# Splitting six experts' weights earlier, reading the first tiles' waits from a table, and two parts of a copy in flight, in a gated cross-attention and mixture-of-experts kernel

## The chip, the cores and the metric

One core of a Trainium2 chip runs the whole program. The metric is the device time of one execution in microseconds (us); of the kernel before there are three runs.

## The reference

`x` is [4, 1024, 256] float32, 4096 tokens of width 256. The block first adds a gated cross-attention (16 heads of 16, keys and values from 154 context rows) to `x`, and then a gated feed-forward:

```
x = x + tanh(g_xattn) * attention(layernorm(x), ctx)
n = layernorm(x)
shared = (silu(n @ sw1) * (n @ sw2)) @ sw3              # sw1, sw2: 256 x 1024, sw3: 1024 x 256
scores = sigmoid(n @ router_w); top 2 of 16 by scores + expert_bias
routed = sum over the 2 experts e of  scores[e] * (silu(n @ rw1[e]) * (n @ rw2[e])) @ rw3[e]    # hidden 256
out = x + tanh(g_ffn) * (shared + routed)
```

With the given inputs (seed 0) the choice of experts is far from even. Of the 8192 (token, choice) pairs, expert 0 gets 3220 and expert 2 gets 3432; in tiles of 128 rows these are 26 and 27 of 69 tiles, and nine of the sixteen experts get no token at all. The kernel provides for 80 tiles, so eleven of them are padding here.

## The kernel before

**Stages.** The kernel is written for the five engines by hand, with semaphores. The first stage (attention, second layernorm, routing, up to about 376 us) isn't touched by the change except for where the tensor `x_sb` lies in SBUF. `x_sb` holds all 4096 rows of the residual, eight chunks of 512 rows (`NCH` = 8, `CH` = 512), each 1024 float32 words per partition.

**Three passes.** A float32 product is made from rounded parts: a tensor is split into a high part (ScalarE copies it to float32r) and a low part (VectorE subtracts the high part from the tensor), and `three_passes` (lines 1625 to 1627) multiplies high by high, high by low and low by high. The weights of the routed experts are split once for all tiles: `w12` holds the up weights `rw1` and `rw2` of all 16 experts (1024 words per partition for each expert), ScalarE writes `w12_hi` (line 1405) and VectorE `w12_lo` (line 1554), which lies in `w12`'s own place.

**The shared expert.** `run_chunks` runs `shared(c, i)` over the eight chunks. Each chunk has eight steps (`HT` = 8): TensorE makes 128 hidden columns (`h_done` counts them), ScalarE applies silu and later casts the product to its high part, VectorE multiplies and makes the low part, and TensorE adds the step's down product two steps later (`act_used`). `add_outputs(c)` on VectorE adds chunk c's result to `x_sb` (`y_added`), and SyncE's `store_base(c)` (line 1241) writes that chunk to the DRAM tensor `sums` (`base_stored`). During the same stage GpSimd scatters the normalized rows to their experts' slots (`place`, lines 1330 and 1332).

**The seam.** `w12_hi` lies over `shared_w` and what follows it, so all splits come after the shared expert's matmuls. `split_order` takes first the experts that lie only over the shared up weights, then the others, which need the shared down products to be over too. VectorE's last `add_outputs` stands after two of the sixteen low parts. TensorE waits for `w12_ready` = 16 before its first routed up product.

**SyncE's queue.** It is in order: after the last rows are scattered it loads two experts' up weights (those whose place the scattered rows had used), waits for the last `h_done`, stores chunk 6's base, loads tiles 0 and 1, the late down weights, then stores chunk 7's base, waits until all bases have landed, and loads `homes` (line 1272), for each of 80 x 128 slots the destination row and the gate, 8 bytes each.

**The routed tiles.** For each of 80 tiles TensorE turns the rows (line 1675), makes the up product, turns the hidden rows and makes the down product (line 1698). VectorE's `outputs` scales the result with the gate into one of four buffers `ys`, for which it waits until the tile four before has been stored. GpSimd's `store_tile` (line 1356) adds the buffer's rows into `sums` by an indirect DMA with accumulation, counted in `ys_stored[i]`. Two tiles of different experts can hold the same token, and two such additions must not be in flight together. So a tile always waits for the tile two before it. From tile 6 on it waits for the tile just before only if that is of another expert: `tile_wait` holds this, made by VectorE in `tiles_experts`. The first six tiles always wait for the tile before.

**The end.** SyncE waits until all real tiles have landed in `sums` (`all_landed`, line 1277) and copies `sums` to the output in eight parts of 512 KB (line 1283), each after the landing of the part before. The eleven padding tiles are added to rows behind the 4096 real ones in the meantime, and the kernel waits for them too.

Of the kernel before, what the change touches and what calls it, by code (L numbers as in the profile page):

```python
# [5 lines left out]
F32 = mybir.dt.float32  # L6
# [123 lines left out]
def flamingo_block(nc, x, ctx_in, g_xattn, g_ffn, wq, bq, wk, bk, wv, bv, wo, bo,  # L130
# [65 lines left out]

    x_sb = sbuf("x_sb", [P, NT, D])
    x_chunks = x_sb[:].rearrange("p (c t) d -> p c t d", t=CHUNK_TILES)

# [14 lines left out]

    shared_w = sbuf("shared_w", [P, KC * 2 * SH + HT * D])
# [859 lines left out]
    with ExitStack() as st:  # L1075
# [3 lines left out]
        def ps(name):  # L1079
# [18 lines left out]
        w12_hi = over("shared_w", 0, "w12_hi", [P, E, KC, 2 * RH], F32R)  # L1098
        assert place["act_all"] + 4 * 8 * CH == place["shared_w"] + 4 * E * KC * 2 * RH
# [32 lines left out]

        ys = [over("before", 0, "ys0", [P, D]), sb("ys1", [P, D])]
        ys += [over("x_sb", (i + 1) * D, f"ys{2 + i}", [P, D]) for i in range(YS - 2)]
# [17 lines left out]
        homes = over("x_sb", 0, "homes", [P, TILES, 2], I32)  # L1152
# [3 lines left out]
        rows = [w12[:, 0:EARLY].rearrange("p e c n -> p (e c n)").rearrange("p (i t d) -> p i t d", i=2, d=D)[:, i]  # L1156
# [8 lines left out]
        w12_loaded, w12_hi_ready = sem("w12_loaded"), sem("w12_hi_ready")  # L1165
# [23 lines left out]
        base_stored = sem("base_stored")  # L1189
        out_stored = sem("out_stored")  # L1190
# [21 lines left out]
        with nc.Block() as block:  # L1212
            @block.sync
            def _(sp):
# [6 lines left out]
                def load_w12(experts):  # L1221
                    for kc in range(KC):
                        for u, w in enumerate((rw1, rw2)):
                            sp.dma_start(w12[:, experts, kc, u * RH:(u + 1) * RH],
                                         w[experts, kc * P:(kc + 1) * P, :].rearrange("e p n -> p e n")
                                         ).then_inc(w12_loaded, 16)
# [7 lines left out]
                load_w12(slice(EARLY, E))  # L1234
# [39 lines left out]
                counts = [sp.value_load(all_landed[0:1, i:i + 1], min_val=16 * (TOPK * T // P // YS),  # L1274
                                        max_val=16 * (TILES // YS)) for i in range(YS)]
# [3 lines left out]
                for c in range(NCH):  # L1279
                    rows_ = slice(c * CH, (c + 1) * CH)  # L1280
                    if c:
                        sp.wait_ge(out_stored, 16 * c)
                    sp.dma_start(out_rows[rows_, :].rearrange("(p t) d -> p t d", p=P),
                                 sums[rows_, :].rearrange("(p t) d -> p t d", p=P)).then_inc(out_stored, 16)
                for i in range(YS):
                    sp.wait_ge(ys_stored[i], 16 * (TILES // YS))
                sp.wait_ge(out_stored, 16 * NCH)

            @block.gpsimd
            def _(pool):  # L1290
# [3 lines left out]
                def const(ins):  # L1294
# [11 lines left out]
                             base=0, channel_multiplier=0, **fl))  # L1306
# [61 lines left out]
            def _(act):  # L1368
# [70 lines left out]
            def _(dve):  # L1439
# [47 lines left out]
                def tiles_experts():  # L1487
# [12 lines left out]
                    v.tensor_scalar(all_landed[:], tile_f[:, 0:YS], 16.0, None, ALU.mult).then_inc(tiles_ready, 1)  # L1500
# [37 lines left out]

                def add_outputs(c):
# [34 lines left out]
                def outputs(t, i):  # L1574
# [4 lines left out]
                    else:  # L1579
                        dve.wait_ge(ys_stored[i], (t - i) * (16 // YS))  # L1580
# [188 lines left out]
```

## Time and profile before

| | |
|---|---|
| runs | 915.01, 918.13, 919.17 us, median 918.13 |
| the profiled execution | 916.7 us |
| its span, first to last instruction | 915.0 us |
| mean granted clock of TensorE | 0.946 of full speed |
| TensorE busy | 803.4 us (88%) |
| VectorE, ScalarE, GpSimd busy | 498.7, 351.5, 321.0 us |

The shared stage ends at about 653 us, the first routed up product starts at 672, the last real tile has landed at 878 and the span ends at 915. In the rows further down, times are microseconds from the start of the span. In a row of a timeline the first number is the start, the second the duration, and a bracket at the end gives how long the engine was idle before, with what released it. "SPq" is SyncE's instruction queue, where DMAs are issued; xN is a count of instructions merged into one row.

### The profile page before, as it was taken

The page shows a single profiled execution, that of the slowest core. Times are in us where ns is not written, and L with a number is a line of the kernel's source. Part 1 is how long each engine was busy: PE and PEld are TensorE (multiplying, and loading weights), DVE is VectorE, ACT ScalarE, POOL GpSimd, SP SyncE. Part 2 cuts the span into 40 slices and gives each one's busy share as a digit, 9 for nine tenths or more (in the row PEclk, how much of TensorE's full clock was granted, in tenths as well). Part 3 has the DMA queues.
Part 4 walks back from the last instruction along what each step waited for, and adds up shares of the span by engine and source line. Part 5 has one row for each costly group of instructions (what it writes and reads, how often), then busy time and mean ns, then how long its engine had stood idle before and what let it go on. Part 6 is the DMA issues. An engine that isn't in the chain of part 4 may idle for free.

```text
span 915.0 us, 14603 instructions
## 1 busy us (share of the span) xinstructions
PE 803.4 (88%) x4180; PEld 615.4 (67%) x4181; DVE 498.7 (55%) x1291; ACT 351.5 (38%) x676; POOL 321.0 (35%) x339
## 2 busy tenths in 40 slices
PE   3785999999998875699999999999569999999981
PEld 2552666666665543488888888888547888888870
DVE  2582767767766432385334334433765666666641
ACT  2223665665665662223233233332722222222220
POOL 3001012112111020127676275265004665654454
PEclk9795999999999987799999999999879999999996
DMA  8863637737637310665422312312544665665566
GB/s 145 235 192 108 197 104 208 220 105 207 197 105 256 106 47 32 232 209 164 115 66 84 103 50 77 103 69 77 165 32 77 103 103 92 101 100 89 94 139 154
DMA packets 106870, 115.74 MB, mean 126 GB/s; under 512 B 35037, under 2 KB 85581, under 8 KB 106701
## 3 DMA queue, kind: packets, MB, share of 16 engines
q1 hardware_dynamic: 73624, 85.15, 32.0%
q0 software_dynamic: 16640, 18.95, 12.5%
q10 hardware_dynamic: 16565, 11.12, 4.5%
q8 instruction: 21, 0.34, 0.2%
q14 instruction: 20, 0.16, 0.1%
HBM read 61.67 MB, written 57.41 MB: 130 GB/s over the span
## 4 chain that ended last, share of the span: by engine, by line
PE 42%; DVE 7%; DMA 5%; issue 2%; ACT 2%; POOLq 1%; DVEq 0%; POOL 0%; ACTq 0%
PE bank L1625 11%; PE bank L1626 11%; PE bank L1627 11%; PE bank L1698 6%; DMA sums<-ys,tile_home 5%; DVE w_lo L1554 2%; PE bank L1675 2%; PE bank L1691 1%; DVE x_sb L1544 1%; DVE act_s L1517 1%; ACT act_hi L1393 1%; ACT act_s L1391 1%; DVE act_lo L1520 1%; DMA xT<-xn2T_cols 0%; POOLq L1346 0%
## 5 line engine op out<-in xcount | busy, mean ns | idle before, releaser
L1356 POOL DMA_INDIRECT sums<-ys,tile_home x80 | 124.5, 1556 | 149.3 <-DVE ys L1582 97.4
L861 DVE TENSOR_REDUCE mx<-S 128x2 f32<-128x308 f32 x256 | 107.6, 472 | 44.5 <-PE S L1036 43.2
L1625 PE MATMUL bank<-xT_hi,s_hi 128*128 128x512 f32 x256 | 100.7, 393 | 1.6 <-DVE act_s L1517 1.2
L1517 DVE TENSOR_TENSOR act_s<-act_s,bank 128x512 f32<-128x512 f32 x64 | 44.1, 688 | 104.4 <-ACT act_s L1391 104.3
L1626 PE MATMUL bank<-xT_lo,s_hi 128*128 128x512 f32 x256 | 100.4, 392 | 0.0
L1627 PE MATMUL bank<-xT_hi,s_lo 128*128 128x512 f32 x256 | 99.6, 389 | 0.0
L693 ACT ACTIVATE probs<-S 128x512 f32<-128x512 f32 x160 | 89.9, 601 | 15.4 <-PE S L1048 8.2
L1330 POOL DMA_INDIRECT slots_x<-w,idx x64 | 67.7, 1058 | 70.8 <-DMA w<-xn_rows 49.3
L1625 PE MATMUL bank<-w_hi,xsT_hi 128*128 x160 | 70.9, 443 | 20.1 <-DVE xsT_lo L1561 20.1
L1391 ACT ACTIVATE act_s<-bank 128x512 f32<-128x512 f32 x64 | 38.2, 597 | 123.2 <-PE bank L1627 123.2
L1698 PE MATMUL bank<-w,hidT 128*128 x320 | 82.5, 380 | 0.4 <-issue 0.4
L1036 PE MATMUL S<-k_st,q_st 96*128 96x308 f32 x256 | 74.3, 373 | 6.4 <-DMA q_st<-query_rows 6.0
L1625 PE MATMUL bank<-s_hi,act_hi 128*128 128x256 f32 x256 | 72.8, 284 | 2.4 <-DVE x_sb L1544 2.4
L1332 POOL DMA_INDIRECT slot_home<-home_now,idx x64 | 65.6, 1026 | 21.4 <-issue 21.4
L1626 PE MATMUL bank<-s_lo,act_hi 128*128 128x256 f32 x256 | 72.5, 283 | 0.0
L1627 PE MATMUL bank<-s_hi,act_lo 128*128 128x256 f32 x256 | 72.5, 283 | 0.0
L1416 ACT CAST xsT_hi<-bank 128x256 fp32r<-128x256 f32 x80 | 29.7, 372 | 109.3 <-PE bank L1675 109.3
L1520 DVE TENSOR_TENSOR act_lo<-act_s,act_hi 128x512 fp32r<-128x512 f32 x64 | 44.4, 694 | 44.0 <-ACT act_hi L1393 44.0
L1048 PE MATMUL S<-q_st,k_st 98*128 98x512 f32 x128 | 58.2, 511 | 9.3 <-DVE mx L861 9.3
L1393 ACT CAST act_hi<-act_s 128x512 fp32r<-128x512 f32 x64 | 39.8, 622 | 62.9 <-DVE act_s L1517 62.9
L1627 PE MATMUL bank<-w_hi,xsT_lo 128*128 x160 | 63.5, 397 | 0.0
L1626 PE MATMUL bank<-w_lo,xsT_hi 128*128 x160 | 63.1, 395 | 0.0
(176 smaller groups left out, 1573.2 us busy)
## 6 DMA issues: line engine op xcount, KB each, us to landing
q_st<-query_rows SPq DMA_DIRECT2D x48, 256.0 KB, 4.3
slots_x<-zeros SPq DMA_DIRECT2D x40, 256.0 KB, 4.4
xs<-slots_x ACTq DMA_DIRECT2D x78, 128.0 KB
w<-in_L_ffn_routed_w_dram SPq DMA_DIRECT2D x4, 1792.0 KB, 16.9
x_sb<-in_x_dram SPq DMA_DIRECT2D x8, 512.0 KB, 5.5
query_rows<-qh SPq DMA_DIRECT2D x16, 256.0 KB, 2.0
query_rows<-ql SPq DMA_DIRECT2D x16, 256.0 KB, 2.0
xn_rows<-xn2c SPq DMA_DIRECT2D x8, 512.0 KB, 5.4
```

The costliest lines, as they stand in the source:

```text
L693: s.activation(probs[:, g % 2, i, :], bank(q, "ST", u)[:], ACT.Exp, scale=SCALE).then_inc(probs_ready, 1)
L861: v.reduce_max(mx[:, t, :, p], bank(q, kind, u)[:, 0:2 * SK].rearrange("p (k i) -> p i k", i=2), AX).then_inc(sa_read, 1)
L1036: mm(bank(q, kind, u)[:, 0:2 * SK], q_st[chunk % 3][0:ROWS, p, t * P:(t + 1) * P], k_st[chunk // 2 % 2][0:ROWS, keys_of(p)[2]], start=True ...
L1048: last = mm(into, keys[:, first:first + 2 * P - 1:2], q_st[q % 3][:, p, :], start=True, stop=True)
L1330: pool.indirect_dma_start(out=x_rows, out_offset=at_slot, in_=rows[i][:, t, :], in_offset=None).then_inc(rows_placed[i], 16)
L1332: pool.indirect_dma_start(out=slot_home, out_offset=at_slot, in_=home_now[i][:, t, k, :], in_offset=None).then_inc(rows_placed[i], 16)
L1356: pool.indirect_dma_start(out=sums, out_offset=bass.IndirectOffsetOnAxis(ap=tile_home[i][:], axis=0), in_=ys[i][:], in_offset=None, comput ...
L1520: v.tensor_tensor(act_lo[m % 4][:], act_s[m % 4][:], act_hi[m % 4][:].bitcast(F32), ALU.subtract).then_inc(act_ready, 1)
L1625: mm(out_, lhs_hi, rhs_hi, start=start, stop=False)
L1626: mm(out_, lhs_hi, rhs_lo, start=False, stop=False)
L1627: return mm(out_, lhs_lo, rhs_hi, start=False, stop=stop)
L1698: last = mm(bank[6 + i][:, 0:D], hidT[i][:, r, :], w3[:, bass.ds(e, 1), r, :].rearrange("p o n -> p (o n)"), start=r == 0, stop=r == NR - 1)
```

## The change

Three things are changed.

First, the splits. `x_sb` now lies directly before `shared_w`, and `w12_hi` begins at `x_sb`: the high part of expert e (0 to 7) lies on chunk e's rows of `x_sb`, experts 8 to 13 on the shared weights, and 14 and 15 on the start of the shared up weights' high parts. Experts 0 to 5 (`PRE` = 6) are split inside the last shared chunk, one in each of its steps 2 to 7, once the bases of chunks 0 to 5 have landed. Expert 6 follows after chunk 6's base, then 8 to 11, 14, 15, 12, 13, and last expert 7, for which ScalarE waits until chunk 7's base has landed (`last_stored` = 32). VectorE's last `add_outputs` comes after seven low parts. The rows to be scattered now use the place of experts 14 and 15, so these two are loaded late. SyncE no longer waits for the last `h_done` before chunk 6's base and tiles 0 and 1, and it loads `homes` ahead of storing chunk 7's base. `homes` and two of the `ys` buffers move from `x_sb` to the place of the shared up weights' high parts.

Second, the waits of the first tiles. Tiles 1 to 5 read `tile_wait` as all later tiles do. So that no wait can be for zero, each `ys_stored` starts at 16, counted up by four small DMAs (`ticks`), and every value compared with it is 16 higher.

Third, the copy at the end uses two semaphores, and a part waits for the part two before it.

```diff
-        w12_hi = over("shared_w", 0, "w12_hi", [P, E, KC, 2 * RH], F32R)
+        w12_hi = over("x_sb", 0, "w12_hi", [P, E, KC, 2 * RH], F32R)
...
-        up_only = [e for e in range(E) if e * expert_words < KC * 2 * SH
-                   or 0 <= e * expert_words - (KC * 2 * SH + HT * D) < KC * 2 * SH]
-        split_order = up_only + [e for e in range(E) if e not in up_only]
+        PRE = NCH - 2
+        up_words, down_words = KC * 2 * SH // expert_words, HT * D // expert_words
+        up_only = [e for e in range(NCH, E) if not up_words <= e - NCH < up_words + down_words]
+        split_order = list(range(NCH - 1)) + up_only + [e for e in range(NCH, E) if e not in up_only] + [NCH - 1]
...
@@ SyncE
-                load_w12(slice(EARLY, E))
+                load_w12(slice(0, E - EARLY), w12_loaded)
...
-                    sp.dma_start(sums_t[:, c], x_chunks[:, c]).then_inc(base_stored, 16)
+                    sp.dma_start(sums_t[:, c], x_chunks[:, c]).then_inc(base_stored if c < PRE else last_stored, 16)
...
-                load_w12(slice(0, EARLY))
-                sp.wait_ge(h_done, HT * NCH)
+                load_w12(slice(E - EARLY, E), w12_late_loaded)
                 store_base(NCH - 2)
...
                 load_w3(slice(LATE, E))
-                store_base(NCH - 1)
-                sp.wait_ge(base_stored, 16 * NCH)
                 sp.dma_start(homes[:], slot_home.rearrange("(t p) o -> p t o", p=P), allow_slow_non_contiguous=True
                              ).then_inc(homes_loaded, 16)
+                store_base(NCH - 1)
...
-                    if c:
-                        sp.wait_ge(out_stored, 16 * c)
+                    if c >= 2:
+                        sp.wait_ge(out_stored[c % 2], 16 * (c // 2))
@@ GpSimd
-                    first = isinstance(t, int) and t < YS + 2
-                    if not first:
-                        prior = pool.value_load(tile_wait[0:1, bass.ds(t, 1)], min_val=16, max_val=16 * (TILES // YS))
+                    if not isinstance(t, int) or t >= 1:
+                        prior = pool.value_load(tile_wait[0:1, bass.ds(t, 1)], min_val=16, max_val=16 * (TILES // YS) + 16)
                     pool.wait_ge(home_ready, t + 1)
                     pool.wait_ge(ys_ready, t + 1)
-                    if first and t >= 1:
-                        pool.wait_ge(ys_stored[(t - 1) % YS], 16 * ((t - 1) // YS + 1))
-                    if not first:
-                        pool.wait_ge(ys_stored[(i - 2) % YS], (t - 2 - (i - 2) % YS) * (16 // YS) + 16)
+                    if not isinstance(t, int) or t >= 2:
+                        pool.wait_ge(ys_stored[(i - 2) % YS], (t - 2 - (i - 2) % YS) * (16 // YS) + 32)
                         pool.sem_inc(pool_holds, 1)
+                    if not isinstance(t, int) or t >= 1:
                         pool.wait_ge(ys_stored[(i - 1) % YS], prior)
...
+                for i in range(YS):
+                    pool.dma_start(ticks[i:i + 1, :], ident[0:1, 0:QUAD]).then_inc(ys_stored[i], 16)
+                for i in range(YS):
+                    pool.wait_ge(ys_stored[i], 16)
                 pool.wait_ge(tiles_ready, 2)
                 pool.wait_ge(homes_loaded, 16)
-                pool.wait_ge(base_stored, 16 * NCH)
+                pool.wait_ge(base_stored, 16 * PRE)
+                pool.wait_ge(last_stored, 32)
@@ ScalarE
+                def high_w12(e):
+                    s.copy(w12_hi[:, e], w12[:, e]).then_inc(w12_hi_ready, 1)
...  in shared(c, i), after the step's cast to act_hi
+                        if isinstance(c, int) and c == NCH - 1 and m >= HT - PRE:
+                            if m == HT - PRE:
+                                act.wait_ge(w12_loaded, 16 * 2 * KC)
+                                act.wait_ge(base_stored, 16 * PRE)
+                            high_w12(m - (HT - PRE))
...
-                act.wait_ge(w12_loaded, 16 * 4 * KC)
+                act.wait_ge(last_stored, 16)
+                high_w12(NCH - 2)
                 act.wait_ge(h_done, NCH * HT)
-                for n, e in enumerate(split_order):
-                    if n == len(up_only):
+                act.wait_ge(w12_late_loaded, 16 * 2 * KC)
+                for e in split_order[NCH - 1:]:
+                    if e == up_words + NCH:
                         act.wait_ge(act_used, NCH * HT)
-                    s.copy(w12_hi[:, e], w12[:, e]).then_inc(w12_hi_ready, 1)
+                    if e == NCH - 1:
+                        act.wait_ge(last_stored, 32)
+                    high_w12(e)
@@ VectorE
...  in shared(c, i), after the step's act_lo
+                        if isinstance(c, int) and c == NCH - 1 and m >= HT - PRE:
+                            low_w12(m - (HT - PRE))
...
-                for n, e in enumerate(split_order):
-                    if n == 2:
-                        add_outputs(NCH - 1)
-                    dve.wait_ge(w12_hi_ready, n + 1)
-                    v.tensor_tensor(w12_lo[:, e], w12[:, e], w12_hi[:, e].bitcast(F32), ALU.subtract
-                                    ).then_inc(w12_ready, 1)
+                low_w12(PRE)
+                add_outputs(NCH - 1)
+                for n in range(PRE + 1, E):
+                    low_w12(n)
```

`low_w12(n)` waits for the n-th high part and makes the low part of that expert.

## Rows read from the trace of the kernel before

**Rows 1.** The page: the chain of waits, shares of the whole span by engine.

```profile
PE 42%; DVE 7%; DMA 5%; issue 2%; ACT 2%; POOLq 1%; DVEq 0%; POOL 0%; ACTq 0%
```

**Rows 2.** Sums by stretch, the seam: busy us of five engines, clock, DMA share, GB/s.

```profile
653.00:672.00 19.00, 1.09 (x4) 0.71 (x4) 18.89 (x21) 13.10 (x16) 0.00 (x0) 0.56 0.81 146
```

**Rows 3.** Chain of waits, in order of time, the seam: start, us, what.

```profile
651.40 2.36 DVE w_lo L1554 x2
653.76 1.57 DVE x_sb L1544 x4
655.33 15.89 DVE w_lo L1554 x14
...
672.27 0.79 PE bank L1625
```

**Rows 4.** Instructions on the weights' parts: duration in ns, min/median/max, first and last start.

```profile
L1554 DVE TENSOR_TENSOR w_lo<-w,w_hi x16: 1215/1222/1226, 651.4 to 670.0; 128x1024 fp32r<-128x1024 f32 x16
L1405 ACT CAST w_hi<-w x16: 1040/1041/1046, 650.3 to 664.5; 128x1024 fp32r<-128x1024 f32 x16
```

**Rows 5.** Timeline of ScalarE and VectorE, steps 6 and 7 of the last shared chunk.

```profile
645.61 0.62 ACT L1393 CAST act_hi<-act_s 128x512 fp32r<-128x512 f32 x1 [0.76 <-DVE act_s L1517]
648.44 0.60 ACT L1391 ACTIVATE act_s<-bank 128x512 f32<-128x512 f32 x1 [2.21 <-PE bank L1627]
...
649.07 0.69 DVE L1517 TENSOR_TENSOR act_s<-act_s,bank 128x512 f32<-128x512 f32 x1 [2.11 <-ACT act_s L1391]
```

**Rows 6.** Timeline of SyncE's queue, at the seam and at the end.

```profile
614.50 0.32 SPq L1241 DMA_DIRECT2D sums<-x_sb  x1
635.98 1.92 SPq L1224 DMA_DIRECT2D w<-in_L_ffn_routed_w_dram  x4
...
650.13 1.10 SPq L1230 DMA_DIRECT2D w<-in_L_ffn_routed_w_dram  x2
655.36 0.34 SPq L1241 DMA_DIRECT2D sums<-x_sb  x1
661.51 0.37 SPq L1272 DMA_DIRECT2D homes<-slot_home  x1
...
878.27 31.88 SPq L1283 DMA_DIRECT2D out_dram<-sums  x8
```

**Rows 7.** Timeline of TensorE, down products of tiles 9, 11 and 19.

```profile
703.61 1.03 PE L1698 MATMUL bank<-w,hidT 128*128 x4
...
711.46 1.03 PE L1698 MATMUL bank<-w,hidT 128*128 x4
...
732.98 1.03 PE L1698 MATMUL bank<-w,hidT 128*128 x4
```

**Rows 8.** Timeline of GpSimd, scatter-adds of tiles 0, 1, 6, 26 and 79.

```profile
681.59 1.61 POOL L1356 DMA_INDIRECT sums<-ys,tile_home  x1 [47.23 <-DVE ys L1582]
686.19 1.59 POOL L1356 DMA_INDIRECT sums<-ys,tile_home  x1 [2.99 <-DVE ys L1582]
...
706.80 1.56 POOL L1356 DMA_INDIRECT sums<-ys,tile_home  x1 [0.33 <-issue]
...
756.81 1.56 POOL L1356 DMA_INDIRECT sums<-ys,tile_home  x1 [3.05 <-DVE ys L1582]
...
906.64 1.55 POOL L1356 DMA_INDIRECT sums<-ys,tile_home  x1 [1.81 <-DMA sums<-ys,tile_home]
```

**Rows 9.** SyncE's waits from 870 us on: in total, times, longest.

```profile
SPq L1283 <- DMA out_dram<-sums: 27.7, 7, 4.5
```

**Rows 10.** DMA from 845 to 916: packets, MB, share of engines; issues, landing us.

```profile
q1 hardware_dynamic: 256, 4.19, 17.9%
...
out_dram<-sums SPq DMA_DIRECT2D x8, 512.0 KB, 4.3
```

**Rows 11.** DMA issues of 600-700, 706-833 and 878-915, median us to landing.

```profile
homes<-slot_home SPq DMA_DIRECT2D x1, 80.0 KB, 7.5
...
sums<-ys,tile_home POOLq DMA_INDIRECT x51, 3.9
...
sums<-ys,tile_home POOLq DMA_INDIRECT x11, 4.3
```

More of the change, by code:

```diff
@@ L213, in flamingo_block @@
     tg = sbuf("tg", [P, 2])
+    x_sb = sbuf("x_sb", [P, NT, D])
+    x_chunks = x_sb[:].rearrange("p (c t) d -> p c t d", t=CHUNK_TILES)
     shared_w = sbuf("shared_w", [P, KC * 2 * SH + HT * D])
@@ L1097, in flamingo_block @@
         w12_lo = over("w12", 0, "w12_lo", [P, E, KC, 2 * RH], F32R)
-        w12_hi = over("shared_w", 0, "w12_hi", [P, E, KC, 2 * RH], F32R)
-        assert place["act_all"] + 4 * 8 * CH == place["shared_w"] + 4 * E * KC * 2 * RH
+        w12_hi = over("x_sb", 0, "w12_hi", [P, E, KC, 2 * RH], F32R)
         expert_words = KC * 2 * RH
-        up_only = [e for e in range(E) if e * expert_words < KC * 2 * SH
-                   or 0 <= e * expert_words - (KC * 2 * SH + HT * D) < KC * 2 * SH]
-        split_order = up_only + [e for e in range(E) if e not in up_only]
+        assert expert_words == CHUNK_TILES * D and place["shared_w"] == place["x_sb"] + 4 * NT * D
+        assert place["shared_hi"] == place["shared_w"] + 4 * (KC * 2 * SH + HT * D)
+        PRE = NCH - 2
+        up_words, down_words = KC * 2 * SH // expert_words, HT * D // expert_words
+        up_only = [e for e in range(NCH, E) if not up_words <= e - NCH < up_words + down_words]
+        split_order = list(range(NCH - 1)) + up_only + [e for e in range(NCH, E) if e not in up_only] + [NCH - 1]
+        assert E - NCH - up_words - down_words <= up_words
         LATE = E - 4 * KC * CH // (NR * D)
@@ L1131, in flamingo_block @@
         hid = [sb(f"hid{i}", [P, D]) for i in range(2)]
+        ticks = nc.dram_tensor("ticks", [YS, QUAD], F32, kind="Internal").ap()
         ys = [over("before", 0, "ys0", [P, D]), sb("ys1", [P, D])]
-        ys += [over("x_sb", (i + 1) * D, f"ys{2 + i}", [P, D]) for i in range(YS - 2)]
+        ys += [over("shared_hi", KC * SH + (i + 1) * D, f"ys{2 + i}", [P, D]) for i in range(YS - 2)]
         xsT_hi, xsT_lo = ([over("hot", (2 * part + i) * D, f"{name}{i}", [P, KC, P], F32R) for i in range(2)]
@@ L1151, in flamingo_block @@
         home_now = [sb(f"home_now{i}", [P, CHUNK_TILES, TOPK, 2], I32) for i in range(2)]
-        homes = over("x_sb", 0, "homes", [P, TILES, 2], I32)
+        homes = over("shared_hi", KC * SH, "homes", [P, TILES, 2], I32)
         tile_home = [sb(f"tile_home{i}", [P, 1], I32) for i in range(YS)]
         EARLY = 2 * CHUNK_TILES * D // (KC * 2 * RH)
-        rows = [w12[:, 0:EARLY].rearrange("p e c n -> p (e c n)").rearrange("p (i t d) -> p i t d", i=2, d=D)[:, i]
+        rows = [w12[:, E - EARLY:E].rearrange("p e c n -> p (e c n)").rearrange("p (i t d) -> p i t d", i=2, d=D)[:, i]
                 for i in range(2)]
@@ L1188, in flamingo_block @@
         ys_stored = [sem(f"ys_stored{i}") for i in range(YS)]
-        base_stored = sem("base_stored")
-        out_stored = sem("out_stored")
+        base_stored, last_stored = sem("base_stored"), sem("last_stored")
+        out_stored = [sem(f"out_stored{i}") for i in range(2)]
         IOTAS = 7
@@ L1219, in _, with load_w12 @@
                                  ).then_inc(rows_loaded[i], 16)
-                def load_w12(experts):
+                def load_w12(experts, done):
                     for kc in range(KC):
@@ L1225, in load_w12 @@
                                          w[experts, kc * P:(kc + 1) * P, :].rearrange("e p n -> p e n")
-                                         ).then_inc(w12_loaded, 16)
+                                         ).then_inc(done, 16)
                 def load_w3(experts):
@@ L1269, in _ @@
                 load_w3(slice(LATE, E))
-                store_base(NCH - 1)
-                sp.wait_ge(base_stored, 16 * NCH)
                 sp.dma_start(homes[:], slot_home.rearrange("(t p) o -> p t o", p=P), allow_slow_non_contiguous=True
                              ).then_inc(homes_loaded, 16)
-                counts = [sp.value_load(all_landed[0:1, i:i + 1], min_val=16 * (TOPK * T // P // YS),
-                                        max_val=16 * (TILES // YS)) for i in range(YS)]
+                store_base(NCH - 1)
+                counts = [sp.value_load(all_landed[0:1, i:i + 1], min_val=16 * (TOPK * T // P // YS) + 16,
+                                        max_val=16 * (TILES // YS) + 16) for i in range(YS)]
                 for i in range(YS):
@@ L1280, in _ @@
                     rows_ = slice(c * CH, (c + 1) * CH)
-                    if c:
-                        sp.wait_ge(out_stored, 16 * c)
+                    if c >= 2:
+                        sp.wait_ge(out_stored[c % 2], 16 * (c // 2))
                     sp.dma_start(out_rows[rows_, :].rearrange("(p t) d -> p t d", p=P),
-                                 sums[rows_, :].rearrange("(p t) d -> p t d", p=P)).then_inc(out_stored, 16)
+                                 sums[rows_, :].rearrange("(p t) d -> p t d", p=P)).then_inc(out_stored[c % 2], 16)
                 for i in range(YS):
-                    sp.wait_ge(ys_stored[i], 16 * (TILES // YS))
-                sp.wait_ge(out_stored, 16 * NCH)
+                    sp.wait_ge(ys_stored[i], 16 * (TILES // YS) + 16)
+                for i in range(2):
+                    sp.wait_ge(out_stored[i], 16 * (NCH // 2))
             @block.gpsimd
@@ L1305, in _ @@
                 const(g.iota(landed[:].rearrange("p (n i) -> p n i", i=YS), pattern=[[16, TILES // YS + 1], [0, YS]],
-                             base=0, channel_multiplier=0, **fl))
+                             base=16, channel_multiplier=0, **fl))
                 const(g.memset(ones[:], 1.0))
@@ L1499, in tiles_experts @@
                     then(v.reduce_sum(tile_f[:, 0:YS], same[:].rearrange("p (n i) -> p i n", i=YS), AX))
-                    v.tensor_scalar(all_landed[:], tile_f[:, 0:YS], 16.0, None, ALU.mult).then_inc(tiles_ready, 1)
+                    v.tensor_scalar(all_landed[:], tile_f[:, 0:YS], 16.0, 16.0, ALU.mult, ALU.add).then_inc(tiles_ready, 1)
                 dve.wait_ge(iotas_done, IOTAS)
@@ L1537, in shared, with low_w12 @@
                                 tiles_experts()
+                def low_w12(n):
+                    e = split_order[n]
+                    dve.wait_ge(w12_hi_ready, n + 1)
+                    v.tensor_tensor(w12_lo[:, e], w12[:, e], w12_hi[:, e].bitcast(F32), ALU.subtract
+                                    ).then_inc(w12_ready, 1)
                 def add_outputs(c):
@@ L1579, in outputs @@
                     else:
[L1580 removed]
+                        dve.wait_ge(ys_stored[i], (t - i) * (16 // YS) + 16)
                     v.tensor_copy(tile_home[i][:], homes[:, bass.ds(t, 1), 0]).then_inc(home_ready, 1)
```

4 lines of the change are left out of this document (1 added, 3 removed).

## The prediction

> **What bounds the kernel now.** I read the chain of waits first, to see what the end hangs on, then the sums by stage, then each engine's timeline at the three places that the diff touches. The chain over the whole span is TensorE's own matmuls, with scatter-adds of results into sums at its end [rows 1]. The change edits no matmul, so it can only gain where TensorE stands still or where the end waits for a DMA. There are three such places.
>
> *The seam between the shared and the routed experts.* In the 19 us from 653 to 672 TensorE is busy for 1.09 us, VectorE for 18.89 [rows 2]. The chain shows why: from 651.40 VectorE makes two low halves of the up weights (2.36), adds the last chunk's outputs (1.57), makes fourteen more (15.89), and only then turns to the first tile; the first routed matmul starts at 672.27 [rows 3]. ScalarE's high halves are cheaper (1041 ns each against 1222) [rows 4] and finish first. So the seam is VectorE's queue, at 15.89/14 = 1.135 us a piece back to back.
>
> *The first tiles.* GpSimd sends tiles 1 to 5 out one at a time, each after the landing of the one before; the first two starts are at 681.59 and 686.19, 4.6 us apart [rows 8], while TensorE makes a tile in 2.69 us (tiles 11 to 19, 711.46 to 732.98 [rows 7]). With four result buffers the backlog reaches TensorE at tile 10: down products start at 703.61 (tile 9) and 711.46 (tile 11) [rows 7]. Two steps at 2.69 would be 5.38; they took 7.85, so 2.47 us are lost.
>
> *The tail.* SyncE copies sums to the output in eight parts of 512 KB from 878.27 on, when the last real tile has landed; the part before is waited for each time, 27.7 us over seven waits, 3.96 each [rows 6, 9]. The eight issues span 31.88 us, so a part takes (31.88 - 0.49)/7 = 4.5 us, and the last, issued at 909.7, lands some 4.3 later, 35.7 after the copy began [rows 6, 10]. Meanwhile eleven padding tiles (69 to 79) still go through, the last sent at 906.64 [rows 8].
>
> **The change part by part.**
>
> *1. Six experts' splits go into the last shared chunk.* This works only if both engines have room there. In a step of 4.18 us ScalarE ends its cast at 645.61 + 0.62 = 646.23 and next starts at 648.44; a high half of 1.04 ends at 647.27, 1.17 before that. VectorE can then run its low half of 1.22 to about 648.5, before its next product at 649.07 [rows 4, 5]. The margin is 0.6 us, six times. TensorE waits for none of it while the margin holds. If it were gone, each step would lose the overrun, at most 1.22 - 0.6 = 0.6, 3.6 us for six; I take nothing. The new waits ahead of ScalarE's first early split are on the fourteen early experts' load (long landed) and on the bases of chunks 0 to 5; the last of these is stored at 614.50 [rows 6], and the first early split comes near 630.
>
> After the last shared cast, before: 16 low halves. After: the sixth early one (its high half is the last step's), expert 6's, then the outputs, then nine: 11. Five fewer at 1.135 = **5.7 us**. The outputs end at about 655.3 either way, nine pieces end at 665.5, and with the 1.05 us that now lie between the last piece (671.22) and the first matmul (the first tiles' low halves among them), TensorE starts at 666.6 instead of 672.27 [rows 3]. Its clock starts from the same low level in both, as it still idles for 10 us (mean 0.56 of the 2.4 GHz level in that stretch now [rows 2]).
>
> *2. The last piece gets a new wait.* Expert 7's high half now lies on chunk 7's rows of x_sb, so ScalarE must wait until the base of chunk 7 has landed in sums. Behind that wait stand its loads of tiles 2 and 3 and the casts of tiles 0 and 1. On SyncE's queue that store stands behind more than now: the load of homes (80 rows of 8 bytes per partition, 10,240 pieces) moves ahead of it. Now the base store is issued at 655.36 and has landed by 661.51, when homes is issued, which waits for it; ahead of it in the queue are 2 MB of late down weights. Homes takes 7.5 us by itself [rows 6, 11]. After: chunk 6's base and tiles 0 and 1 leave at about 638, behind the late up weights of 635.98, so the down weights are issued at the last shared product of TensorE, the 648.44 of ScalarE's start, instead of 650.13 [rows 5, 6]. They end some 3 us sooner (1.7 of issue, and 0.77 MB no longer just ahead of them), homes' own data takes some 4.5 of its 7.5 us (its issue and receipt, some 3 us, overlap), and the base lands near 661.5 - 3 + 4.5 = 663. VectorE wants expert 7 at 665.5 - 1.1 = 664.4, so ScalarE must have it by 663.4. Below: no delay. Above: all 7.5 us of homes behind the old landing, 661.5 - 1.7 + 7.5 = 667.3, 3.9 us late. I take 0 (the sum says 0.4 us to spare), and keep 3.9 for the range.
>
> *3. First tiles' waits from the table.* It drops the wait for the tile before where both are of one expert. By the inputs, expert 0 gets 3,220 (token, choice) pairs, 26 tiles. The trace agrees: after tile 5 the next start that waits for a landing in full is tile 26's at 756.81, idle 3.05, where tile 6's idle was 0.33 [rows 8]. So tiles 1 to 5 lose the wait and go two at a time, as tiles 6 to 25 do, beside which TensorE keeps 2.69. Gain **2.5 us**; bounds 0 (the backlog forms anyway) and 2.5 (all of it). The added value_load is one more short instruction in a queue that idles 3 us between tiles.
>
> *4. Four small DMAs (ticks) and the shifted counts.* GpSimd issues them after its last scatter, in the 47.23 us that it now idles before tile 0's addition [rows 8]: nothing. Were that cover gone, four issues of up to 1.6 us, 6 us.
>
> *5. Two parts of the copy in flight.* A part's 4.5 us is mostly not data: in the last 71 us SyncE's queue holds the sixteen engines for 17.9%, 12.7 us for eight parts, 1.6 us each [rows 10]. Alone, the copy would go from 35.7 us to four pairs of 4.5 to 6, some 21. But the end then belongs to the padding tiles: the last is sent 28.4 us after the copy starts and lands 4.3 later, at +32.7 [rows 6, 8, 11]. So the copy alone gives at most 35.7 - 32.7 = **3.0 us**. The stores react as well: they land in 3.9 us in the middle of the stage and in 4.3 beside the copy [rows 11]. With two parts in flight they are hit harder for 21 us and not at all later. If interference is spread as bytes are, the total stays. Low bound of the gain: 0 (five pairs each 0.6 us later, 3.0). High bound: ten intervals at 2.5, as from tile 6 to tile 26 (706.80 to 756.81, 20 of them [rows 8]), end at +0.4 + 25.0 + 3.9 = 29.3, gain 6.4. I take 3.0, the value of unchanged stores.
>
> The Trainium skill speaks against this part: its page "SBUF — State Buffer", section "Can I just issue two DMAs to hit both halves?", reports that two DMAs at once ran only 6% faster than one and in effect serialize. By that the copy's 35.7 would become 33.7 and part 5 would give 2.0. The trace's 1.6 us of packets in a 4.5 us period speaks for more, as what overlaps here is the latency.
>
> **Sum.** Profiled execution: 916.7 us, span 915.0, 1.7 around it. Less 5.7, 2.5 and 3.0 = 11.2: 905.5, span 903.8. It was 1.4 below the median 918.13 of the runs; from the median the same 11.2 give **906.9**, so 907.
>
> **The rivals.**
>
> *A. The base behind homes holds the seam.* For: packets of one queue, 10,240 of them, ahead of a store that TensorE now indirectly waits for; margin 0.4 us. Against: the down weights start sooner. Price 1 to 3.9 us, time 908 to 911.
>
> *B. The copy gives nothing.* The padding stores, hit by two parts at once, end as late as the copy did, or the two parts serialize. For: landings that are already 0.4 longer beside one part. Against: 1.6 of 4.5 us. Time 907 + 3 = 910. (By the Trainium skill's 6%, on the page named above, it would be 908.)
>
> *C. The tail gives all.* The stores, freed after 20 us, close up to 2.5 us. Time 907 - 3.4 = 903.6.
>
> *D. The pairs don't form at the start*, because expert 0 is not that large or stores collide: 907 + 2.5 = 909.5.
>
> *E. Slower.* Same place as A: the 8-byte packets share the engines with the late weights and stretch. The gain of 11.2 is eaten once the base lands at 663.4 + 11.2 = 674.6, and the kernel is slower by 0.5% once it lands at 679.2. That needs homes to take 7.5 + 16 us. For it: nothing but its packet count. At a landing of 680 the time is 907 + 16.6 = 923.6.
>
> **How the numbers follow.** Forecast 0.50, A 0.16, B 0.14, C 0.10, D 0.06, E 0.04. Half a percent (4.6 us, about what a measurement of this kernel can tell from no change) lies at 913.5. A with B and D together (3.9 + 3 + 2.5 = 9.4 lost) gives 916, so some 0.06 of them falls within; with the rest of E's lighter cases I say faster 0.89, same 0.08, slower 0.03. The range holds C's end and A with part of B: 902.5 to 912.
>
> **What would show it.** Right: TensorE's first routed up product at 666 to 667; w_lo x5 or x6 before 651; down products 2.69 us apart through tile 11; GpSimd's tiles 1 to 5 with gaps below 3 us; the wait list with SyncE's copy waits under 15 us in all; the end of the span at a scatter-add, not at a copy. Wrong: ScalarE idle before its last w_hi with the base store as releaser; gaps in TensorE's last shared chunk; scatter landings above 5 us at the median in the tail.

## The result

| | before | after |
|---|---|---|
| median of 20 runs | 918.17 us | 914.37 us |
| lowest and highest | 914.79 to 923.31 | 910.70 to 917.39 |
| span of the profiled execution | 915.0 us | 913.4 us |

The ratio of after to before is 0.9964 (95% interval 0.9950 to 0.9978), that is 3.3 us faster, between 2.0 and 4.6. Forecast were 11.2 us and a time of 907.0 (902.5 to 912.0). The time lies outside the range, and the gain is a third of the forecast.

To find where the rest went, I cut both traces at the same events: the start of ScalarE's last shared silu, TensorE's first routed up product, the down products of tiles 0 and 11, the first part of the copy, GpSimd's last addition, the end of the span. The first column is the first stage and seven and a half shared chunks, which the change hardly touches; over all profiled executions of this study it runs from 645.5 to 651.8 us, and these 1.7 us are chance.

| us | until last silu | seam, to first up product | to tile 0's down product | tiles 0 to 11 | tile 11 to the copy | copy to last addition | last addition to end |
|---|---|---|---|---|---|---|---|
| before | 648.44 | 23.83 | 6.80 | 32.39 | 166.81 | 28.37 | 8.36 |
| after | 650.17 | 18.59 | 7.96 | 29.98 | 168.32 | 30.19 | 8.19 |
| change | +1.73 | -5.24 | +1.16 | -2.41 | +1.51 | +1.82 | -0.17 |

Without the first column these add up to 3.3 us, as the runs have it.

**The seam after.** The chain of waits, in order of time (start, us, what), where [rows 3] stood before:

```profile
652.05 1.05 ACT w_hi L1390
653.12 2.36 DVE w_lo L1562 x2
655.49 1.58 DVE x_sb L1570 x4
657.08 8.34 DMA sums<-x_sb
665.45 1.05 ACT w_hi L1390
666.52 1.23 DVE w_lo L1562
667.75 0.68 DVE xsT_lo L1584 x2
668.43 0.34 issue
668.76 0.79 PE bank L1648
```

The chain no longer runs through VectorE's fourteen pieces. It runs through the store of chunk 7's base, 8.34 us long, and then ScalarE's last high part and VectorE's last low part. The timelines of the two engines:

```profile
665.45 1.04 ACT L1390 CAST w_hi<-w 128x1024 fp32r<-128x1024 f32 x1 [3.83 <-DMA sums<-x_sb]
...
666.52 1.23 DVE L1562 TENSOR_TENSOR w_lo<-w,w_hi 128x1024 fp32r<-128x1024 f32 x1 [0.39 <-ACT w_hi L1390]
```

ScalarE waited 3.83 us for the store, but VectorE was only just done with the others and idled for 0.39 us, so the new wait costs 0.4 us and no more. The timeline of SyncE's queue shows what the store stood behind (compare [rows 6]):

```profile
650.16 1.00 SPq L1233 DMA_DIRECT2D w<-in_L_ffn_routed_w_dram  x2
651.21 1.52 SPq L1272 DMA_DIRECT2D homes<-slot_home  x1
657.08 5.30 SPq L1244 DMA_DIRECT2D sums<-x_sb  x1
...
875.02 16.84 SPq L1284 DMA_DIRECT2D out_dram<-sums  x8
```

The load of homes took 13.3 us to land (7.5 alone, [rows 11]), and even the issue of the base store took 5.3 us instead of 0.34. In the last row the eight parts of the copy are issued within 16.84 us instead of 31.88.

**The clock after the seam.** Sums by stretch, the granted clock third from the end, where 1.00 is the 2.4 GHz level and 0.50 the 1.2 GHz level. First the kernel before, then after:

```profile
672.00:675.00 3.00, 2.73 (x7) 2.06 (x8) 0.00 (x0) 0.00 (x0) 0.00 (x0) 0.50 0.02 5
...
676.00:679.00 3.00, 3.00 (x18) 2.43 (x17) 1.67 (x5) 1.13 (x3) 0.00 (x0) 1.00 0.22 64
```

```profile
668.00:674.00 6.00, 5.24 (x13) 4.12 (x14) 1.26 (x4) 0.76 (x2) 0.00 (x0) 0.50 0.10 25
...
675.00:679.00 4.00, 4.00 (x23) 3.33 (x22) 2.39 (x7) 1.22 (x4) 0.00 (x0) 1.00 0.12 33
```

In both the clock is at half when the routed products begin. Before, it is back at full 3.6 us after the first of them, after the change 6.1 us.

**The last shared chunk after.** Timeline of ScalarE and of VectorE, steps 6 and 7 (compare [rows 5]):

```profile
647.87 1.05 ACT L1390 CAST w_hi<-w 128x1024 fp32r<-128x1024 f32 x1
650.17 0.60 ACT L1400 ACTIVATE act_s<-bank 128x512 f32<-128x512 f32 x1 [1.25 <-PE bank L1650]
...
648.95 1.22 DVE L1562 TENSOR_TENSOR w_lo<-w,w_hi 128x1024 fp32r<-128x1024 f32 x1 [0.26 <-ACT w_hi L1390]
650.80 0.69 DVE L1535 TENSOR_TENSOR act_s<-act_s,bank 128x512 f32<-128x512 f32 x1 [0.63 <-ACT act_s L1400]
```

ScalarE is idle for 1.25 us and VectorE for 0.63 us before their next work, the margins that the prediction had worked out; the steps are still 4.18 us long.

**The tail after.** Timeline of GpSimd, tiles 69 and 79 (the last was at 906.64 in [rows 8]):

```profile
875.44 1.56 POOL L1356 DMA_INDIRECT sums<-ys,tile_home  x1 [3.05 <-DVE ys L1605]
...
905.21 1.55 POOL L1356 DMA_INDIRECT sums<-ys,tile_home  x1 [0.72 <-issue]
```

SyncE's waits from 600 us on (total, times, longest):

```profile
SPq L1287 <- DMA sums<-ys,tile_home: 17.2, 1, 17.2
SPq L1284 <- DMA out_dram<-sums: 12.6, 6, 3.0
...
SPq L1215 <- PEq L1215: 3.9, 1, 3.9
```

The copy's own waits fell from 27.7 to 12.6 us, as meant. But SyncE then waits 17.2 us for the padding tiles' additions, and after these have landed another 3.9 us in the last line of the block (L1215), where all engines meet. The instructions of that line show whom it waits for. First the kernel before, then after: duration in ns, and start:

```profile
L1212 POOLq DRAIN  x1: 8335/8335/8335, 906.4 to 906.4; - x1
L1212 SPq DRAIN  x1: 13/13/13, 913.7 to 913.7; - x1
```

```profile
L1215 POOLq DRAIN  x1: 8224/8224/8224, 905.0 to 905.0; - x1
L1215 SPq DRAIN  x1: 13/13/13, 909.5 to 909.5; - x1
```

Each engine's queue ends the block with a drain instruction, and GpSimd's takes 8.3 us. In the kernel before it ran to 914.8, and SyncE, done with the whole copy, arrived at 913.7 and waited for it; the other three engines' drains were over by 899.4. The copy wasn't the end of the kernel before. This could have been read before: the chain's last piece was GpSimd's queue at L1212, and SyncE's wait list had this at the same line:

```profile
SPq L1212 <- PEq L1212: 1.2, 1, 1.2
```

The list names TensorE's queue, but that engine's drain had been over since 896.4, so the wait was for another: GpSimd.

### The profile page after: what moved, and what is told of

Its sections match the earlier page's. It is cut to its first block, busy times and chain, and to the rows that moved or that the text cites. A ratio compares the mean times of both kernels' runs of the same rounds, so it can differ in the third digit from the quotient of the medians.

```text
span 913.4 us, 14629 instructions
## 1 busy us (share of the span) xinstructions
PE 806.8 (88%) x4180; PEld 617.6 (68%) x4181; DVE 499.2 (55%) x1291; ACT 351.9 (39%) x676; POOL 322.5 (35%) x343
## 3 DMA queue, kind: packets, MB, share of 16 engines
q1 hardware_dynamic: 73624, 85.15, 32.4%
## 4 chain that ended last, share of the span: by engine, by line
PE 39%; DMA 9%; DVE 5%; issue 2%; ACT 2%; POOLq 1%; DVEq 0%; POOL 0%; ACTq 0%
PE bank L1648 11%; PE bank L1649 10%; PE bank L1650 10%; DMA sums<-ys,tile_home 7%; PE bank L1721 5%; DVE x_sb L1570 1%; PE bank L1698 1%; PE bank L1714 1%; DVE act_s L1535 1%; DMA sums<-x_sb 1%; ACT act_hi L1402 1%; ACT act_s L1400 1%; DVE act_lo L1538 1%; POOLq L1347 0%; DMA xT<-xn2T_cols 0%
```

## The experiments

**Only the copy, on the kernel before.**

```diff
-                    if c:
-                        sp.wait_ge(out_stored, 16 * c)
+                    if c >= 2:
+                        sp.wait_ge(out_stored[c % 2], 16 * (c // 2))
```

> The kernel before, with nothing changed but the copy at the end: two parts in flight. Theory 1 (GpSimd sets the end): in the trace of before GpSimd's drain after its last scatter-add runs to 914.8, behind SyncE's last landing at 913.5, so a faster copy gives nothing, and two parts at once slow the padding tiles' additions: from the copy's start to the last addition's start 30 to 31 us instead of 28.4, the time 1 to 2 us longer than before. Rival (the prediction's): the copy sets the end, the time is 3 us shorter.

Measured: ratio 1.0057 (1.0034 to 1.0080), 5.2 us slower, median 922.49 against 916.70 of the runs beside it. From the copy's start to the last addition 32.67 us instead of 28.37, then 7.93 to the end. SyncE's waits:

```profile
SPq L1286 <- DMA sums<-ys,tile_home: 19.9, 1, 19.9
SPq L1283 <- DMA out_dram<-sums: 12.3, 6, 3.0
SPq L1212 <- PEq L1212: 3.8, 1, 3.8
```

The rival falls: a faster copy, 12.3 instead of 27.7 us of waits, gives a slower kernel. The loss is larger than the 1 to 2 us expected. The tail of this execution explains 3.9 of it (40.60 against 36.73); tiles 0 to 11 took 33.86 instead of 32.39, which this edit doesn't reach (the four executions with the old waits range from 32.4 to 33.9 there).

**The copy put back, in the changed kernel.** The same lines the other way.

> The changed kernel with its copy put back to one part at a time. Theory 1: 1 to 2 us faster than the changed kernel (about 5 us faster than before), with 28 to 29 us from the copy's start to the last addition's start. Rival: 3 us slower than the changed kernel, level with before.

Measured: ratio to before 0.9939 (0.9916 to 0.9961), median 910.38. The changed kernel has 0.9964, so without its third part it is 2.3 us faster by the middle values; the two intervals overlap, and the sign rests as much on the experiment before and on the tail's length. From the copy to the last addition 28.78 us. Over all executions with the full set of additions, each waiting as in the kernel before, this stretch is 28.1 to 29.2 us in the seven with one part of the copy at a time, and 30.2 and 32.7 in the two with two parts. Why two parts cost 5.2 us in the kernel before and 2.3 in the changed one isn't settled.

**Only the splits, on the kernel before.**

```diff
-        w12_hi = over("shared_w", 0, "w12_hi", [P, E, KC, 2 * RH], F32R)
+        w12_hi = over("x_sb", 0, "w12_hi", [P, E, KC, 2 * RH], F32R)
...
+                        if isinstance(c, int) and c == NCH - 1 and m >= HT - PRE:
+                            low_w12(m - (HT - PRE))
```

(and the rest of the first part of the change)

> The kernel before with only the splits changed (six experts in the last shared chunk, the new places, homes loaded ahead of chunk 7's base). The changed kernel's trace has 18.6 us from the last shared silu's start to the first routed up product, where before had 23.8, but TensorE's clock rose 6.1 us after that product and not 3.4. Theory 2: the seam gives 5.2, and a longer stay at the low clock takes 1.2 back: 4 us faster than before. Rival: the longer stay was chance in one execution; then 5.2 faster, and the clock rises after 3.4 us here.

Measured: ratio 0.9948 (0.9934 to 0.9961), 4.8 us faster. Seam 18.55 us, from the first up product to tile 0's down product 7.48 instead of 6.80. Theory 2's 4 us and the rival's 5.2 both lie in the interval (3.6 to 6.1); the clock did rise late here too, 5.1 us after the first up product.

**Only the first tiles' waits, on the kernel before.**

```diff
-                    if first and t >= 1:
-                        pool.wait_ge(ys_stored[(t - 1) % YS], 16 * ((t - 1) // YS + 1))
...
+                    if not isinstance(t, int) or t >= 1:
+                        pool.wait_ge(ys_stored[(i - 1) % YS], prior)
```

(and the ticks and counts that it needs)

> The kernel before with only the first tiles' waits from the table (and the four small DMAs it needs). Both theories: down products of tiles 0 to 11 in 30.0 us instead of 32.4, 2.4 us faster than before; if the backlog's gain is given back later (additions at the expert boundaries 56 to 68 wait for landings, not for TensorE), under 1 us.

Measured: ratio 0.9986 (0.9974 to 0.9999), 1.3 us faster. Tiles 0 to 11 took 30.39 us, but tile 11 to the copy 167.78. Over all executions with the old waits (before, the copy alone, the splits alone, the drain experiment) tile 11 to the copy was 166.8 to 167.5, over the nine with the table's waits 167.8 to 168.9: about 1.0 us of 2.4 to 3 comes back as a loss. It isn't in the tiles next to the gain: tiles 11 to 19 take 21.52 us in both. It is in tiles 61 to 68, 18.8 to 19.2 us in the four executions with the old waits, 19.6 to 20.1 in eight with the table's and 21.7 in the ninth (the one with 26 extra products). There experts change often, the additions wait for each other's landing, and TensorE, coming earlier, waits for buffers (tile 68's down product comes 153.4 to 154.0 us after tile 11's with the old waits, 154.1 to 154.8 with the table's, and 156.3 in that ninth). One step there, from tile 58's addition to tile 59's, was also longer with the table, 5.3 to 5.8 us instead of 4.5 to 4.9, in all nine against all four. Why, I can't say.

**No additions for padding tiles 70 to 79**, with two parts of the copy in flight and with one. Both leave out that work.

```diff
-                run_tiles(pool, YS + 2, TILES, store_tile, 2 * YS)
+                run_tiles(pool, YS + 2, 70, store_tile, 2 * YS)
```

> The changed kernel (two parts of the copy in flight) without the additions of padding tiles 70 to 79; they only add to rows that nothing reads. Theory 1: GpSimd's last addition is then tile 69's, sent about when the copy starts, so its drain is over some 9 us after that and the copy sets the end: copy start to end of span 19 to 23 us, 16 us or more below the changed kernel. Rival (the padding tiles' products or the copy itself set the tail): the end comes less than 8 us sooner.

> The same without the additions of padding tiles 70 to 79, but with the copy one part at a time. Theory 1: the copy's latency now shows: copy start to end of span 33 to 36 us, so 12 to 15 us slower than with two parts in flight, the gain that two parts have when nothing hides them. Rival (two transfers at once serialize, gain 6%): at most 2 us apart.

Measured: 894.37 us (ratio 0.9758, 0.9722 to 0.9793) and 905.90 (0.9883, 0.9855 to 0.9912). From the copy's start to the end of the span 22.75 and 32.52 us. GpSimd's drain, then SyncE's and (with pairs) VectorE's, first with pairs and then with single parts:

```profile
L1215 POOLq DRAIN  x1: 10422/10422/10422, 871.5 to 871.5; - x1
L1215 SPq DRAIN  x1: 13/13/13, 892.2 to 892.2; - x1
L1215 DVEq DRAIN  x1: 582/582/582, 893.1 to 893.1; - x1
```

```profile
L1215 POOLq DRAIN  x1: 9296/9296/9296, 872.3 to 872.3; - x1
L1215 SPq DRAIN  x1: 13/13/13, 904.3 to 904.3; - x1
```

GpSimd is long done. With single parts the copy sets the end; with pairs SyncE is done at 892.2 and VectorE, with the padding tiles' results, ends last at 893.7. SyncE is done with the copy 21.0 us after its start with pairs and 32.3 with single parts, so pairs are worth 11.3 us to the copy, 9.8 in the stretch from its start to the end, and 11.5 in the medians, where 12 to 15 were expected. So the working for the copy's latency was sound (21 us forecast for the copy alone). The Trainium skill's page "SBUF — State Buffer" (section "Can I just issue two DMAs to hit both halves?") reports 6% for two DMAs on two SBUF tiles. That doesn't hold for these 512 KB copies between two DRAM tensors: 32.3/21.0 is 54% more. The gain exists, but the padding tiles' additions and the drain behind them hid it.

**GpSimd waits for its last landings**, in the kernel before.

```diff
+                for i in range(YS):
+                    pool.wait_ge(ys_stored[i], 16 * (TILES // YS))
```

> The kernel before, with GpSimd waiting at its end until all four counters say that the last additions have landed. Its drain took 8.3 us, and the last addition lands some 4 us into it. If the drain is a fixed time after GpSimd's last instruction, the end moves from 8.2 to about 12 us after the last addition's start, 4 us slower. If the drain lasts until a fixed time after the addition was sent, the end stays at 8.2 and the drain itself is 4 us long.

Measured: 918.00 us in one execution, against 916.42. From the last addition's start to the end 9.18 us; the drain started later and was shorter:

```profile
L1212 POOLq DRAIN  x1: 4932/4932/4932, 911.1 to 911.1; - x1
```

It isn't a fixed time from GpSimd's last instruction (that would have been 12). About half of the 8.3 us is the addition's own way to landing, some 4 us, and 4 to 5 us follow that.

**Extra products in the seam**, in the changed kernel with the copy put back.

```diff
+                for _ in range(26):
+                    mm(bank[7][:, 0:P], ident[:], ident[:], start=True, stop=True)
                 pe.wait_ge(w12_ready, E)
```

> The changed kernel with the serial copy, and 26 extra 128-column products on TensorE into a bank that nothing reads, while it waits for the split weights. Theory 2 (the low clock after the idle seam costs over 3 us): the first routed up product starts at the full clock, and from it to the first down product 4.5 to 5.5 us instead of 7.5 to 8. Rival: the low clock there comes from something else than the idle time; it stays at half for 5 us all the same.

Measured: 911.29 us in one execution. The extra products ended at 661.9 and the first routed one started at 666.15. Sums by stretch (the third figure from the end is the granted clock):

```profile
662.00:666.00 4.00, 0.00 (x0) 0.00 (x0) 2.94 (x4) 1.59 (x3) 0.00 (x0) 1.00 0.22 74
666.00:667.50 1.50, 1.35 (x5) 1.11 (x6) 0.00 (x0) 0.00 (x0) 0.00 (x0) 0.92 0.00 0
667.50:670.50 3.00, 3.00 (x9) 2.31 (x8) 0.85 (x2) 0.76 (x2) 0.00 (x0) 0.50 0.14 44
670.50:673.00 2.50, 2.50 (x15) 2.08 (x14) 1.18 (x3) 0.90 (x3) 0.00 (x0) 0.97 0.17 52
```

The clock was full (2.4 GHz) when work began and fell to half after it had begun, some 1.1 us after the first routed product. I read it as the price of the 4.2 us of idle before. First up to first down product 6.72 us, between what the theory and its rival had said.

**Chunk 7's base ahead of homes**, in the same kernel without the extra products.

```diff
+                store_base(NCH - 1)
                 sp.dma_start(homes[:], slot_home.rearrange("(t p) o -> p t o", p=P), allow_slow_non_contiguous=True
                              ).then_inc(homes_loaded, 16)
-                store_base(NCH - 1)
```

> The changed kernel with the serial copy, and chunk 7's base stored ahead of the load of homes. In the changed kernel the base landed 8.3 us after its issue, behind the small packets, and ScalarE waited 3.8 us for it before its last piece. Expected: landing in 3 to 5 us, no wait of ScalarE, and 0.4 us less seam (18.0 instead of 18.4), as VectorE had 0.39 us of idle time there; homes then lands later, but before tile 0 needs it at 30 us after the last silu. Rival (it matters more): the seam shortens by over 1 us. If homes lands too late, tile 0's result waits.

Measured: ratio 0.9936 (0.9915 to 0.9957), against 0.9939 with homes first: no difference that the runs can tell. The seam is 18.11 us instead of 18.43, and ScalarE no longer waits. In the two executions with the base first the seam is 18.11 and 18.12 us, in the seven with homes first 18.42 to 19.06, so the new place of homes cost 0.3 us or more.

**Padding tiles need not wait for the tile before**, in the changed kernel with the copy put back.

```diff
+                    then(v.scalar_tensor_tensor(same[:, 1:TILES], tile_f[:, 1:TILES], float(E), same[:, 1:TILES],
+                                                ALU.is_ge, ALU.max))
```

> The changed kernel with the serial copy, and the table saying for padding tiles that they need not wait for the tile just before (one more small operation on VectorE in chunk 0). Theory 1 (the end is the last addition plus GpSimd's drain): tile 69 no longer waits 4.6 us for tile 68's landing; the last addition starts 26.5 to 27.5 us after the copy's start instead of 28.8, 1.5 to 2 us faster. Rival: the copy ends at the same moment as before (its own end was 1.4 us ahead of the drain's), so at most 1.4 us are gained.

Measured: ratio 0.9936 (0.9912 to 0.9961), level with the kernel without it. The last addition starts 25.49 us after the copy instead of 28.78, but the drain is longer:

```profile
L1215 POOLq DRAIN  x1: 10423/10423/10423, 900.6 to 900.6; - x1
L1215 SPq DRAIN  x1: 13/13/13, 911.2 to 911.2; - x1
```

Copy to end is 35.50 us against 36.91. The last addition starts 3.3 us sooner, but GpSimd's drain is 10.4 us long instead of 8.1 and ends at 911.0, and SyncE arrives 0.2 us after that. So the rival was right that the copy now holds the end, by 0.2 us; but 2.3 of the 3.3 us went into the longer drain, for which no run shows a cause.

**All together**: one part at a time, base first, free padding tiles, and 38 extra products in place of the 26.

> Serial copy, base ahead of homes, free padding tiles, and 38 extra products on TensorE in the seam instead of the 26 that ended 4.2 us before the first routed product (there the clock fell again 1.1 us after it). Expected: full clock through the first tiles, 4.5 to 5.5 us from first up to first down product where 7.6 is without extra products and 6.7 was with 26; seam 18 to 18.6; tail as in the padding run. Together 4 us faster than the changed kernel with a serial copy, 9 to 10 us faster than before. Rival for the clock: it falls all the same, 6.7 us.

Measured: 906.72 us, ratio 0.9898 (0.9877 to 0.9919), 9.4 us faster than before and the fastest complete kernel of the study. The first routed product and the clock:

```profile
667.71 0.49 PE L1649 MATMUL bank<-w_hi,xsT_hi 128*128 x1 [0.39 <-DVE xsT_lo L1585]
```

```profile
668.00:674.00 6.00, 6.00 (x33) 4.82 (x31) 2.66 (x7) 1.89 (x5) 0.00 (x0) 1.00 0.16 44
```

With 0.39 us of idle instead of 10.98 the clock stays full, and from first up to first down product takes 5.26 us. The same stretch was 6.59 us in the base-first kernel, whose seam is as long. Copy to end is 35.49 us, and this time the drain ends last, at 906.8:

```profile
L1215 POOLq DRAIN  x1: 10458/10458/10458, 896.3 to 896.3; - x1
L1215 SPq DRAIN  x1: 13/13/13, 906.1 to 906.1; - x1
```

## Why the prediction was wrong, point by point

The forecast gain was 11.2 us and the measured one 3.3. By the stretches of the profiled executions the missing 7.9 us are 0.5 in the seam, 1.2 up to the first down product, 0.1 in tiles 0 to 11, 1.5 from there to the copy, and 4.65 in the tail (3.0 gained was forecast, 1.65 lost came). The step that failed is step 5.

- *Step 1, six splits in the last chunk: right.* 5.7 us were forecast for the seam and 5.24 came; the missing 0.4 are step 2's. The margins of 1.17 and 0.6 us were measured as 1.25 and 0.63.
- *Step 1, "the same low level in both": a miss of 1.2 us.* The level is the same, but how long it lasts is not. In the four executions with the long seam (23.8 us) the first down product came 6.7 to 7.1 us after the first up product. In the changed kernel it was 7.96, and 7.5 to 7.6 in the four others with a seam near 18.5. It was 6.6 and 7.0 in the base-first and free-padding kernels, whose seams are hardly different (18.1 and 18.9). I had priced the clock's loss as equal; it is 3 to 6 us at half speed. What fixes the moment of its rise stays open. That it costs 1.3 us or more is shown by the extra products: 5.26 us with them, 6.59 in the base-first kernel, 7.5 to 8.0 where the clock rose late.
- *Step 2, the base behind homes: near in size, not nothing.* I took 0 and had 0.4 us to spare; 0.4 were lost, of the 3.9 kept as a bound. The base landed at 665.45 in a trace that runs 1.73 us later than the one before, so at 663.7 on the prediction's scale instead of 663. Homes took 13.3 us to land behind the late weights. ScalarE's 3.83 us of idle was named as a sign of being wrong; nearly all of it lay beside VectorE's work.
- *Step 3, first tiles: right at its place, not at the end.* 2.41 us of 2.5 came by tile 11; about 1.0 was given back before the copy. "Gain 2.5; bounds 0 and 2.5" followed TensorE only to tile 19 and not to the next place where the additions set the pace. The edit alone is worth 1.3 us (0.1 to 2.4). Over all executions tiles 0 to 11 took 32.4 to 33.9 us with the old waits and 30.0 to 30.7 with the table's.
- *Step 4: right.* The four small DMAs took 2.04 us in an idle stretch.
- *Step 5, the copy: the step that failed.* Forecast 3.0 us gained, measured 1.65 lost in the tail. The sum took the end as the copy's last landing (+35.7), and the alternative end as the last addition's landing (+32.7). The end was in fact the last addition plus GpSimd's drain, 28.4 + 8.4 = 36.7, already later than the copy. With that term every gain of the copy is hidden, and what is left is that the additions end later beside two parts: 28.37 to 30.19 us. Even the low bound of this part was 0, no loss; the 1.2 us that SyncE waited at the block's last line spoke against it. The signs named for this part didn't tell it from its failure. The copy's waits fell to 12.6 us, below 15, with nothing gained. The span ended at GpSimd's work, as it had done before the change. And the additions' landings stayed at 3.9 us at the median from 872 us on (4.2 before), below the 5 named; it is single ones on the chain that grew, the longest from 5.71 to 7.03.
- Of the rivals, B (the copy gives nothing) named the right place, but its price of 3 us took the copy's end as the comparison. The true price was 4.7. With what step 3 gave back and the late clock beside it, the time left the range.

## What to carry to other kernels

Before you price the shortening of a last transfer, look at the last line of the program on every engine: who arrives last, and what does it do after its last piece of work. A gain before a stretch that is paced by something else (here the additions at expert boundaries) has to be followed through that stretch, not only to where the backlog is gone. Two chains that end within 1.5 us of each other, as the copy and the additions do here, must be shortened together, and a faster one can slow the other: the additions ended 1.8 us later (after) and 4.3 us later (the copy alone) beside two parts. That this comes from sharing the DMA engines is likely, but no run shows it apart.

## What the runs showed of the hardware

- GpSimd's drain after an indirect DMA lasts 8.0 to 8.3 us in seven kernels (before and after among them), 8.8 in the one with 26 extra products, 4.9 once GpSimd had waited for the landing, and 9.3 to 10.5 in four others whose last additions came earlier beside the copy.
- A DMA of 10,240 pieces of 8 bytes landed in 7.5 us alone and in 13.3 behind 2 MB of weights, and the next DMA on the same queue took 5.3 us to issue instead of 0.34. Issued ahead of the small pieces, that DMA took 0.34 us again.
- TensorE's clock fell to half some 1.1 us after work had resumed, when the idle stretch before had been 4.2 us (one execution); with 0.39 us of idle it didn't fall.
- Eight copies of 512 KB between DRAM tensors took 21.0 us with two in flight at once, and 32.3 one at a time.
